# Top-32 cross attention: finding the largest scores in PSUM, and computing the scores a second time with keys on the partitions

### What is the reference?

```python
TOP_K = 32
SCALE = math.sqrt(HEAD_DIM)
Q = _split_heads(x @ Wq.T + bq, N_HEADS)
K = _split_heads(knowledge_embeddings @ Wk.T + bk, N_HEADS)
V = _split_heads(knowledge_embeddings @ Wv.T + bv, N_HEADS)
scores = jnp.einsum('bhsd,bhnd->bhsn', Q, K) / SCALE
k = min(TOP_K, N)
topk_scores, topk_indices = jax.lax.top_k(scores, k)
sparse_weights = jax.nn.softmax(topk_scores, axis=-1)
sel_V = jnp.take_along_axis(V[:, :, None, :, :], topk_indices[..., None], axis=3)
context = jnp.einsum('bhsk,bhskd->bhsd', sparse_weights, sel_V)
```

### What does the change do?

In the last cross attention the masked weights are no longer made with queries on the partitions. The scores by queries stay in a ring of three PSUM banks, where VectorE takes the eight largest of each set of 128 keys (the sets are now two runs of 64 in one bank); they are neither copied nor exponentiated. From the 32nd and 33rd largest GpSimd makes a threshold, splits it into three bf16 numbers, TensorE transposes them, and they become three more rows of the queries, against rows of ones in the keys. So a second product, with keys on the partitions (a "subtile" is 4 x 128 keys by 256 queries), gives scores less the threshold, seven half tiles later. Of every four subtiles three are pushed: ScalarE takes Relu of -1e20 times the score, TensorE computes the score again and subtracts that from it, and ScalarE exponentiates what is in PSUM. The fourth is copied, and GpSimd makes its mask and multiplies. In the last head VectorE masks instead. No weights are transposed and none are moved. ScalarE copies the results out. The flag for the fallback is worked out once at the end, and it also rises where a query's largest score lies more than 60 (scaled) above its 33rd. The fallback itself stays.

```diff
-    PAIRS = CUT // 2
-    FINDS = 2 * ROUNDS + 2
+    SETS = 4
+    RUN = 64
+    KEYS = 4
+    HELD = 6
+    FINDS = 2 * ROUNDS + 1
+    PER = ST // 4
+    SUBS = NH * PER
+    DIRECT = SUBS - PER
+    LAG = 7
+    by_pool = lambda j: j % 4 == 3 and j < DIRECT
+    by_push = lambda j: j % 4 != 3 and j < DIRECT
...
+                    def keys_by_queries(j, start, stop):
+                        h, i = divmod(j, PER)
                         for k in range(4):
-                            last = nc.tensor.transpose(core.bank[4 + i % 2][:, k * P:(k + 1) * P],
-                                                       p[:, n % 2, (4 * c + k) * P:(4 * c + k + 1) * P], core.ident[:])
...
+                            last = nc.tensor.matmul(pair(j)[:, k // 2, (k % 2) * T:(k % 2 + 1) * T],
+                                                    ks[:, h % KEYS, (4 * i + k) * P:(4 * i + k + 1) * P], qs[:, h, :],
+                                                    start=start(k), stop=stop)
...
+                    def push(j):
...
+                        pe.wait_ge(*eased.reached(j + 1))
+                        keys_by_queries(j, lambda k: k % 2 == 0, False)
+                        for k in range(2):
+                            last = nc.tensor.matmul(pair(j)[:, k, :], minus[:], r[:, j % 2, k * BANK:(k + 1) * BANK],
+                                                    start=False, stop=True)
+                        last.then_inc(*pushed.step())
...
+                    for at in range(SUBS // 2 + LAG + 2):
+                        n, c = at // 2, 4 * (at % 2)
+                        x = 2 * (at - LAG)
+                        if 0 <= x < SUBS:
+                            shift(x)
+                        if n < NT:
+                            score(n, c)
+                        if 0 <= x < SUBS:
+                            shift(x + 1)
+                        if 4 <= x < SUBS + 4:
+                            mix(x - 4)
+                            mix(x - 3)
+                        if n < NT:
+                            score(n, c + 1)
+                        if 0 <= x < SUBS and by_push(x):
+                            push(x)
+                        if n < NT:
+                            score(n, c + 2)
+                        if 0 <= x < SUBS and by_push(x + 1):
+                            push(x + 1)
+                        if n < NT:
+                            score(n, c + 3)
...
+                    def ease(j):
...
+                            nc.scalar.copy(halves(y[:, picks(j) % 2, :]), pair(j)).then_inc(*eased.step())
...
+                            nc.scalar.activation(halves(r[:, j % 2, :]), pair(j), ACT.Relu, scale=-STEEP).then_inc(*eased.step())
...
+                        nc.scalar.activation(halves(pT[:, j % HELD, :]), pair(j), ACT.Exp, scale=scale).then_inc(*weighed.step())
...
+                    def pick(j):
...
+                        chain(nc.gpsimd.tensor_scalar(above, above, 0.0, None, ALU.is_ge))
+                        pool.wait_ge(*weighed.reached(j + 1))
+                        nc.gpsimd.tensor_tensor(pT[:, j % HELD, :], pT[:, j % HELD, :], above, ALU.mult).then_inc(*picked.step())
...
-                        sets = s[n % SB].rearrange("p (j c) -> p c j", c=CUTS)
-                        last = nc.vector.max(cand[:, n % 2, 8 * c:8 * c + 8], sets[:, c, :])
...
+                        sets = ring(place_of(i)).rearrange("p (b a r) -> p a b r", a=SETS, r=RUN)
+                        last = nc.vector.max(cand(n)[:, 8 * j:8 * j + 8], sets[:, a, :, :])
...
-                    def mask(n, pair):
...
-                        nc.vector.tensor_scalar(s[n % SB][:, at], s[n % SB][:, at], top8[:, n % SB, ROUNDS - 1, 7:8],
-                                                None, ALU.is_ge).then_inc(*masked.step())
...
+                    for n in range(NT + 1):
+                        for j in range(CUT * SETS):
+                            if n < NT:
+                                candidate(n, j)
+                            if n >= 1 and j % 2 == 1 and j // 2 < FINDS:
+                                find(n - 1, j // 2)
```

More of the change, by code:

```diff
@@ L2145 @@
 TOP = 32
-CUTS = 32
+GAP = 1e-9
+STEEP = 1e20
+SPREAD = 60.0
 def largest(core, oT, qs, qd, kd, values, scale):
@@ L2161, in largest @@
     CUT = S // BANK
-    PAIRS = CUT // 2
-    PAIR = 2 * BANK
+    SETS = 4
+    RUN = 64
+    KEYS = 4
+    HELD = 6
     ROUNDS = TOP // 8
-    FINDS = 2 * ROUNDS + 2
+    FINDS = 2 * ROUNDS + 1
     NT = NH * TT
[L2167 to L2173, removed]
-    vp = values.vp
+    PER = ST // 4
+    SUBS = NH * PER
+    DIRECT = SUBS - PER
+    LAG = 7
+    stack_in = [core.counter(f"stack_in{i}") for i in range(KEYS)]
+    scored, topped, found, split, turned, placed, shifted, eased, pushed, weighed, picked, chosen, mixed, out_ = (core.counter(x) for x in (
+        "scored", "top", "found", "split", "turned", "placed", "shifted", "eased", "pushed", "weighed", "picked", "chosen", "mixed", "put"))
+    queries_in, ones_in, negated = core.counter("queries_in"), core.counter("ones_in"), core.counter("negated")
+    strips = core.ctxT[:, 0, :]
+    vp = values.vp
+    pair = lambda j: core.psum[:, 2 * (j % 2):2 * (j % 2) + 2, :]
+    by_pool = lambda j: j % 4 == 3 and j < DIRECT
+    by_push = lambda j: j % 4 != 3 and j < DIRECT
+    picks = lambda j: sum(by_pool(i) for i in range(j))
+    pushes = lambda j: sum(by_push(i) for i in range(j))
+    halves = lambda ap: ap.rearrange("p (a b) -> p a b", b=BANK)
+    turn_at = lambda h: 4 * (4 * h + LAG) + h
+    place_of = lambda i: i + max(0, i // 4 - LAG + 4) // 4
+    ring = lambda at: core.bank[4 + at % 3]
+    turned_in = lambda h: ring(turn_at(h)).bitcast(BF16)[0:ROWS_M, 0:T]
     with core.scratch() as flags:
@@ L2178, in largest @@
         with core.scratch() as sb:
[L2179 to L2185, removed]
+            ks = sb("ks", [STACK + ROWS_M, KEYS, S], BF16)
+            EACH = CUT * SETS * 8
+            cands = [core.ctxT[:, 1, :].rearrange("p (n e) -> p n e", e=EACH), sb("cand", [P, NT // 2, EACH])[:]]
+            cand = lambda n: cands[n // (NT // 2)][:, n % (NT // 2), :]
+            left = sb("left", [P, EACH])
+            top8 = sb("top8", [P, NT, ROUNDS + 1, 8])
+            eighth, spread = sb("eighth", [P, NT]), sb("spread", [P, NT])
+            gap, low, rest = sb("gap", [P, 2, TT]), sb("low", [P, 2, TT]), sb("rest", [P, 2, TT])
+            m3 = sb("m3", [P, 2, TT, ROWS_M], BF16)
+            minus = sb("minus", [P, P], BF16)
+            r, y = sb("r", [P, 2, 2 * BANK], BF16), sb("y", [P, 2, 2 * BANK])
+            pT = sb("pT", [P, HELD, 2 * BANK])
+            t32, t33 = top8[:, :, ROUNDS - 1, 7], top8[:, :, ROUNDS, 0]
             with core.block() as block:
@@ L2188, in _ @@
                 def _(sp):
[L2189 to L2193, removed]
+                    for h in range(NH):
+                        if h >= KEYS:
+                            sp.wait_ge(*weighed.reached((h - KEYS + 1) * PER))
+                        stack_keys(sp, ks[:, h % KEYS, :], kd, h, stack_in[h % KEYS])
@@ L2195, in _, with free_ring @@
                 @block.tensor
                 def _(pe):
+                    def free_ring(at):
+                        if at < 0:
+                            return
+                        turns = sum(turn_at(h) < at for h in range(NH))
+                        if any(turn_at(h) == at for h in range(NH)):
+                            pe.wait_ge(*placed.reached(turns + 1))
+                        else:
+                            pe.wait_ge(*topped.reached(min(NT * CUT, at - turns + 1)))
@@ L2197, in score @@
                     def score(n, c):
                         h, t = divmod(n, TT)
+                        i = n * CUT + c
                         if t == 0 and c == 0:
[L2200 to L2205, removed]
@@ L2217, in mix @@
[L2217 to L2222, removed]
+                            pe.wait_ge(*stack_in[h % KEYS].reached(16 * STACK_DMAS * (h // KEYS + 1)))
+                        free_ring(place_of(i) - 3)
+                        nc.tensor.matmul(ring(place_of(i)), qs[0:STACK, h, t * P:(t + 1) * P],
+                                         ks[0:STACK, h % KEYS, c * BANK:(c + 1) * BANK], start=True, stop=True).then_inc(*scored.step())
@@ new lines, in turn @@
+                    def turn(h):
+                        pe.wait_ge(*split.reached(h + 1))
+                        free_ring(turn_at(h) - 3)
+                        for t in range(TT):
+                            last = nc.tensor.transpose(turned_in(h)[:, t * P:(t + 1) * P], m3[:, h % 2, t, :], core.ident16[:])
+                        last.then_inc(*turned.step())
+                    def keys_by_queries(j, start, stop):
+                        h, i = divmod(j, PER)
+                        for k in range(4):
+                            last = nc.tensor.matmul(pair(j)[:, k // 2, (k % 2) * T:(k % 2 + 1) * T],
```

(165 more changed lines are left out.)

36 lines of the change are left out of this document (5 added, 31 removed).

### What did one profiled run look like?

The page is one execution under the profiler, slowest core; times in us unless marked ns, Lnnn a source line. Parts: engine busy times, 40 slices in busy tenths (PEclk is TensorE's granted clock), DMA queues, the critical chain, the costliest instruction groups (busy, mean ns, idle before and its releaser), DMA issues. The chain is left out here.

```text
span 2489.7 us, 34660 instructions
## 1 busy us (share of the span) xinstructions
PE 1840.3 (74%) x12492; PEld 1094.7 (44%) x12492; DVE 1509.0 (61%) x3573; ACT 1181.4 (47%) x1827; POOL 594.0 (24%) x232
## 2 busy tenths in 40 slices
PE   4458998764699953899689964795776767664599
PEld 4433444453344443786334422352343434332378
DVE  4958862677678432223488713255999999955500
ACT  2445664425466720113356642054777777741332
POOL 2660000013500000000500000000777777770000
PEclk9779997877899955899899976895888898876789
DMA  4281300003812014141722123134111111000222
GB/s 114 64 161 23 67 12 18 18 16 106 141 32 47 1 43 150 57 165 62 156 48 52 27 89 136 68 113 76 26 27 26 27 27 26 1 1 2 91 88 96
DMA packets 97467, 155.70 MB, mean 63 GB/s; under 512 B 19573, under 2 KB 80840, under 8 KB 90763
## 3 DMA queue, kind: packets, MB, share of 16 engines
q1 hardware_dynamic: 96523, 150.28, 23.5%
q10 hardware_dynamic: 768, 3.15, 0.8%
HBM read 126.39 MB, written 27.00 MB: 62 GB/s over the span
## 5 line engine op out<-in xcount | busy, mean ns | idle before, releaser
L2213 PE MATMUL psum<-ident,I-16510p 128*128 128x128 f32 x1024 | 197.9, 326 | 154.1 <-POOL I-16510p L2293 154.1
L2293 POOL TENSOR_TENSOR I-16510p<-I-16510p,I-16509s 128x1024 f32<-128x1024 f32 x96 | 228.8, 2384 | 182.3 <-DVE I-16509s L2337 180.3
L2303 DVE MAX8 I-16511cand<-I-16509s 128x8 f32<-128x128 f32 x768 | 235.6, 372 | 26.7 <-ACT I-16509s L2249 26.7
L2213 PEld LDWEIGHTS psum<-ident,I-16510p 128*128 128x128 f32 x1024 | 132.6, 163 | 218.0 <-POOL I-16510p L2293 178.7
L1507 PE MATMUL psum<-area,ctxT 128*128 128x256 f32 x512 | 148.3, 429 | 41.9 <-PEq L97 40.7
L1682 ACT ACTIVATE I-1118pT<-psum 128x1024 f32<-128x1024 f32 x128 | 131.1, 1024 | 64.3 <-PE psum L1626 62.6
L1682 ACT ACTIVATE I-6308pT<-psum 128x1024 f32<-128x1024 f32 x128 | 131.1, 1024 | 63.6 <-PE psum L1626 62.0
L1682 ACT ACTIVATE I-11860pT<-psum 128x1024 f32<-128x1024 f32 x128 | 131.1, 1024 | 62.8 <-PE psum L1626 61.1
L1507 PEld LDWEIGHTS psum<-area,ctxT 128*128 128x128 f32 x512 | 111.3, 220 | 79.7 <-issue 58.4
L1710 DVE TENSOR_REDUCE I-1119pm<-psum 128x1 f32<-128x512 f32 x192 | 122.3, 686 | 25.0 <-PE psum L1603 25.0
L1710 DVE TENSOR_REDUCE I-6309pm<-psum 128x1 f32<-128x512 f32 x192 | 122.3, 686 | 24.7 <-PE psum L1603 24.7
(11 more groups left out here) (647 smaller groups left out, 4172.9 us busy)
## 6 DMA issues: line engine op xcount, KB each, us to landing
I-15059up_w<-in_L_ffn_w SPq DMA_DIRECT2D x8, 1024.0 KB, 11.6
I-15060down_w<-in_L_ffn_w SPq DMA_DIRECT2D x8, 1024.0 KB, 11.4
I-30649up_w<-in_L_ffn_w SPq DMA_DIRECT2D x8, 1024.0 KB, 5.0
I-30650down_w<-in_L_ffn_w SPq DMA_DIRECT2D x8, 1024.0 KB, 7.9
I-10323up_w<-in_L_ffn_w1T SPq DMA_DIRECT2D x8, 896.0 KB, 4.7
I-10324gated_w<-in_L_ffn_w3T SPq DMA_DIRECT2D x8, 896.0 KB, 7.0
I-10325down_w<-in_L_ffn_w2T SPq DMA_DIRECT2D x8, 896.0 KB, 9.1
key_parts<-I-256part SPq DMA_DIRECT2D x48, 128.0 KB
```

The lines of the kernel that those rows point to most:

```text
L2213: last = nc.tensor.transpose(core.bank[4 + i % 2][:, k * P:(k + 1) * P], p[:, n % 2, (4 * c + k) * P:(4 * c + k + 1) * P], core.ident[:])
L2293: nc.gpsimd.tensor_tensor(p[:, n % 2, at], p[:, n % 2, at], s[n % SB][:, at], ALU.mult).then_inc(*picked.step())
L2303: last = nc.vector.max(cand[:, n % 2, 8 * c:8 * c + 8], sets[:, c, :])
```

### What were the times without the change?

| what | us |
|---|---|
| median of 3 runs | 2494.01 (2492.93 to 2494.35) |
| profiled execution, span | 2489.7 |
| TensorE busy in the span | 1840.3 (74%) |
| VectorE busy | 1509.0 (61%) |
| ScalarE busy | 1181.4 (47%) |
| GpSimd busy | 594.0 (24%) |
| 1700 to 2130 us (inside the last cross attention): VectorE busy | 420.00 of 430 |
| the same stretch: TensorE / ScalarE / GpSimd busy | 294.56 / 325.35 / 311.88 |
| the same stretch: granted TensorE clock | 0.83 |

### What did the forecast say?

VectorE was taken to bound the last cross attention: 9.3 + 3.7 = 13.0, put at 13.5 us a tile, 432 us plus about 30 us drain. The stage ends 66 us earlier, so 2494 becomes 2428 us, range 2375 to 2485.

### Did it help?

Faster: a run takes 5.2% less time than it did.

The kernel after takes 2365.9 us (median of 4 runs, 2362.9 to 2369.4), the kernel before 2494.2 us: a ratio of 0.948, 95% interval 0.947 to 0.950.

A forecast was written before the change was run, and what follows sets the result against it.

The forecast's parts named there:

- the fallback: Redoing everything in rounds over 4096 columns if one set holds eight of a query's 32 largest: 38 us a tile, ending near 3650 us.
- the price of a maximum: VectorE's eight-way maximum of 128 columns in the last cross attention: 0.28 to 0.30 us each, 9.3 us a tile.
- finding operations: Nine VectorE operations a tile in the last cross attention, at 0.41 us each: 3.7 us a tile.
- drain of seven half tiles: Work without scores after the last maximum of the last cross attention: about 30 us, ending the stage at about 2166 us.
- the uneven spread of finding operations and pushes: First against second half of a tile, little smoothed by three PSUM banks: pace put at 13.5 us instead of 13.0.
- the gaps between dependent products: On TensorE in the last cross attention: they raise its tile from about 9.7 us to some 11.5 us.

### Why the gain was twice the forecast

**The cause of the outcome.** VectorE set the pace of the stage before: 15.25 us for a tile of 128 queries, busy 428 of 430 us. The change takes its work down to 9.6 us a tile and relieves GpSimd and ScalarE with it, so that a tile takes 11.56 us. In the two profiled executions the 32 tiles give 118 us of the 123 us by which the stage ends earlier; the rest is an earlier start and a shorter drain (the work that follows the last maximum). The whole kernel gains 128 us (2494.2 to 2365.9 us). Two things took the work off VectorE, and runs on the kernel before show both. Reading each set of 128 scores as two runs of 64, and nothing else, brought it to 2449.9 us, 44 us less. Taking the 0/1 masks of VectorE and GpSimd away as well brought it to 2362.8 us in one run, another 87 us. The masks were not taken away alone, so this split holds for this order. The old scheme without the masks was then held by ScalarE (busy 295 of 300 us). The new scheme has relieved ScalarE too (194 of 290 us), and yet it is no faster than the old one without masks: VectorE now waits for scores from TensorE, 1.9 us a tile.

**The step that failed: the price of a maximum.** The prediction put 32 eight-way maxima of 128 columns at 0.28 to 0.30 us each, from the first tile of the kernel before. That row was a read of every 32nd column in SBUF, and the change does not read so any more. With the kernel after, 34 maxima took 6.83 us, 0.20 us each: 2.9 us a tile less than forecast. That they are now read from PSUM is not needed to explain it: read in runs from SBUF, a maximum fell from 0.372 to 0.274 us in the mean, and the first 32 from 8.98 to 6.28 us. A hint lay in the trace before: a maximum over 256 columns, read one after the other, took 0.416 us, only 0.04 us more than one over 128 columns with the step.

**The sum, term by term.** The pace was put at 13.5 us a tile: maxima 9.3, 3.7 for nine finding operations (the maxima and replacements that pick the 32 largest out of 256 candidates), waiting 0.5. Measured: maxima 6.4 (32 x 0.20), finding operations 3.2 (9.6 - 6.4), waiting 1.96 (11.56 - 9.6). The maxima were 2.9 us and the finding operations 0.5 us too dear, the waiting 1.5 us too cheap. The finding operations had been priced by their duration, but the next operation begins before one is over; the timeline of the kernel after (start us, us, work) has 0.41 us of duration and 0.33 us from start to start:

```profile
2070.42 0.41 DVE L2436 MAX8 I-16511top<-I-16510left 128x8 f32<-128x256 f32 x1
2070.75 0.48 DVE L2423 MAX8 I-16509cand<-psum 128x8 f32<-128x128 f32 x2
```

The difference of 1.94 us, over 32 tiles, is 62 us. In the profiled execution the stage ended 57 us earlier than forecast (2109 against 2166 us), since it began 2 us later and drained 3 us longer. That the medians lie 62 us from the forecast as well (2428 against 2366 us) is in part luck. So two errors stood against each other, and the larger one won.

**What held.** VectorE's maxima and finding operations are still the largest load of the stage, though only just. TensorE was put at 9.7 us busy a tile, and has 9.3; ScalarE at 8.6 and has 7.7. TensorE's figure is right as a sum and not in each term: the products of one subtile with the values were put at 0.33 us, and two subtiles took 1.07 us. The drain of seven half tiles was put at 30 us and took 33. The fallback, the way to a slower end, was not taken: after the flag is worked out the kernel goes straight on to the sum of the heads and the output product.

**The waiting.** The prediction laid it to the uneven spread of finding operations and pushes (the second computation of a subtile's scores). More than half of it was an order of work. ScalarE copied a finished head's result only after two operations of 1 us that ease the next two subtiles; TensorE waited for that copy 22.1 us over the stage, 1.57 us in the head looked at closely; there VectorE got its next scores late, and TensorE's granted clock, 1.00 before the wait, was 0.55 over the 3.8 us behind it, most of that stretch at 1.2 instead of 2.4 GHz. Moving the copy ahead gave 2324.0 us, 42 us less than the kernel after: a tile took 10.3 us, and VectorE's idle time before maxima fell from 61 to 27 us. How the 42 us divide between the wait and the lower clock was not measured apart. The prediction had also put TensorE, with the gaps between dependent products, at 11.5 us a tile. The measured 11.56 us lies there, but the moved copy shows that this was no floor, so the agreement is luck. What fills the 27 us that remain was not tried; TensorE's wait for the copy of the thresholds, 25.2 us over the stage in the kernel after, is a candidate.

**What half a gain did.** Cheaper maxima in the kernel before saved 94 us of VectorE's time but only 44 us of the kernel's. The masks, otherwise unchanged, went from 0.91 to 1.38 us in the mean: a mask that began at the start of a GpSimd multiplication took 2.63 us, one that began near its end 0.80. The Trainium skill, "SBUF — State Buffer", section "Who interferes with whom", says that a VectorE operation in a mode with two ports, which a tensor_scalar like the mask can enter, contends with GpSimd: the one that begins first holds a shared pair of ports for the whole instruction, and the other fully blocks. The 2.63 us beside a multiplication of 2.34 us agree with it. In the kernel after VectorE makes masks only in the last head, where GpSimd makes none, so this loss cannot arise there.

**What stays open.** In SBUF a step of 32 columns over all 4096 was dear (0.372 us), and alternating between two runs 256 columns apart was not (0.278 us). In PSUM neither alternating (0.28 us) nor 16 columns 32 apart, eight times over (0.283 us), was dear. That last order was not tried in SBUF, so whether PSUM takes far steps better than SBUF, or only this order is harmless, is not settled; nor is it shown why the step is dear in SBUF. No run made the maxima of the kernel after dear again, so their share of the 128 us rests on the run in SBUF and on the sum above.

### What carries over to other kernels?

Before a duration is carried over from a row, compare the order in which its operand is read, not only its shape: the same 128 columns cost 0.37 or 0.27 us. Price operations that follow at once on each other from start to start, and all of them in the same way. Take work off an engine only with a look at who shares its memory and who is next: half of a gain on VectorE went into masks that stood beside GpSimd's multiplications, and behind both stood ScalarE at 98%. In an in-order queue a short copy that frees a buffer belongs ahead of long operations that nobody waits for yet; here that order alone was worth 42 us.

### What did the runs show of the hardware that was not expected?

- VectorE's eight-way maximum over 128 fp32 columns in SBUF took 0.372 us with a step of 32 columns and 0.274 us in runs. The Trainium skill, "SBUF — State Buffer", section "Door 1: The DMA port swizzle", says that SBUF is read in lines of 16 bytes and that an access to a new line pays. The step of 32 columns agrees; two runs read alternately, 1 KB from column to column, do not: 0.278 us. The measurement decides.
- Consecutive maxima overlap in the trace: each lasts 0.28 us in the trace after, but 34 of them are done in 6.83 us, 0.20 us each.
- At the start of the stage one small operation of VectorE (128 x 128, bf16) lasted 13.4 us beside a GpSimd memset of 13.75 us that had begun 0.4 us before it, at 1687.8 us. It cost nothing, since the first scores came only at 1705.9 us.
